# Maxima matmuls issued by twos behind one wait for two buffers, and two key tiles weighed back to back

## The chip, the cores and the metric

The kernel runs on one core of a Trainium2 chip. The metric is the device time of one execution in microseconds, as the median of several runs. The engines are TensorE (PE in the rows, its weight loads PEld), VectorE (DVE), ScalarE (ACT), GpSimd (POOL) and SyncE (SP), whose queue issues most transfers.

## The reference

A residual stream `x` of 2048 tokens by 128 channels passes a recurrent mixer, a feed-forward block, a latent causal attention and a second feed-forward block. Each feed-forward block contains a full (not causal) attention of 16 heads with 8 channels each, and then a top-2 mixture of 8 experts. The three attentions are what the change touches:

```python
scores = jnp.einsum('bqhd,bkhd->bhqk', q, k) / jnp.sqrt(jnp.float32(Dh))
attn = jax.nn.softmax(scores, axis=-1)
ctx = jnp.einsum('bhqk,bkhd->bqhd', attn, v).reshape(Bb, Ss, Dd)
...
attn = jnp.where(causal[None, None], attn, -jnp.inf)
attn = jax.nn.softmax(attn, axis=-1)
y_lat = jnp.einsum('bhqk,bkl->bhql', attn, c_kv)
```

In the kernel every name of the first feed-forward block begins with F, of the causal attention with L, of the second block with H.

## The kernel before, in words

`attention` is called three times, twice with `causal=False` (F, H) and once with `causal=True` (L). For each head the softmax needs the greatest score of each query ahead of the exponentials, so scores are formed twice.

The **maxima** pass multiplies a query tile of 128 by 512 keys (`item` on PE, L596 for plain ones; L589 for blocks of the three query tiles in `PAIRED_TILES`, for which sums and differences of two keys are used). It writes one of three PSUM buffers `mps` (`MSLOTS = 3`, Fm in the rows). DVE reduces each buffer to one column (L761, or L757 for the paired blocks) and counts `max_free` up, which gives the buffer back. After the last block of a half `a` of the queries, DVE takes the total maximum (L769), POOL splits it in three bf16 parts, PE transposes it (the item "turn", L582), and DVE and POOL bring it into extra rows of `qa`. A head has 52 maxima blocks and two turns.

The **score** pass (`score`, L536) goes over the 16 key tiles for each of the two halves of 1024 queries, two matmuls of 512 columns each, into one of two buffers `sps` (Fs). ACT takes the exponential of all 1024 columns (L684) into a ring of four tiles `prob`. Six entries per head of F and H are not scores but differences for the paired blocks (`differences`, L550), which ACT takes the absolute value of (L667).

The **weighing** (`weigh`, L568) multiplies the exponentials of one key tile by its values in 8 matmul records of 32x256 in float32, onto four column groups of the array; the rows print two weighings that follow one another as x16. The list `weigh_after` says after which score a key tile is weighed.

The contraction of scores and maxima is 60 rows, so each stands in one of two row groups of the array (`r`, rows 0 or 64 on). The first score matmul of an entry has group 0, the second group 1.

The order on every engine is written out ahead: `entries` is the list of scores and differences of a head (38 entries for F and H, 24 for L), and `shared` puts the maxima of the list `FLAT` ahead of the entries, by costs. Below, entry 4 means the fifth in this list, and [m m] S stands for two maxima and then the two matmuls of a score (D for differences, T for the turn, W for a weighing). PE executes this in order: a wait for `max_free` also holds up the scores and weighings behind it. Before the change every maxima matmul waits by itself, for the item three ahead of it:

```python
if not (isinstance(c, int) and c <= MSLOTS):
    pe.wait_ge(max_free, c - MSLOTS)
```

DVE does the maxima in the same order, and once per head, ahead of the maxima of entry 19 (of 12 in L), the division of the head before (`divide`, a reciprocal L774 and a product L777).

Of the kernel before, what the change touches and what calls it, by code (L numbers as in the profile page):

```python
# [20 lines left out]
MSLOTS = 3  # L21
# [30 lines left out]
GROUPS = 2  # L52
# [38 lines left out]
def attention(nc, name, xT, wq, wk, wv, consts, out_yT, causal):  # L91
# [200 lines left out]
    NSCORE = [len(items) for items in SCORES]  # L292
    KTS = [8, 16] if causal else [NT, NT]
    NS, NK = sum(NSCORE), sum(KTS)
    LAST_ITEM = [{block[0]: n for n, item in enumerate(items) for block in item} for items in SCORES]
# [5 lines left out]
    def maxima_plan(a, paired):  # L301

        return [(t, kb, "pair" if t in paired else min(BANK, keys(8 * a + t) - kb * BANK)) for t in range(8)
                for kb in range(NB // 2 if t in paired else NB) if kb * BANK < keys(8 * a + t)]

    MAXES = [maxima_plan(a, PAIRED) for a in range(2)]
    FIRST = maxima_plan(0, range(8)) if PAIRED else MAXES[0]
    BEFORE = 4
    PM = len(MAXES[0]) + len(MAXES[1]) + 2
    FLAT = ([(0, 0, j) for j in range(BEFORE)] + [(-1, 1, "turn")] + [(0, 0, j) for j in range(BEFORE, len(MAXES[0]))]  # L310
            + [(0, 1, j) for j in range(BEFORE)] + [(0, 0, "turn")] + [(0, 1, j) for j in range(BEFORE, len(MAXES[1]))])
    PLACE = {(a, j): (n if d == 0 else n + PM) for n, (d, a, j) in enumerate(FLAT)}

    def max_cost(a, j):
        if j == "turn":
            return 250
        return 680 if MAXES[a][j][2] == "pair" else 110 + MAXES[a][j][2]

    spent = np.cumsum([0] + [max_cost(a, j) for _, a, j in FLAT] * 2)

    def score_cost(entry):
        if entry[0] == "pair":
            return 990
        item = SCORES[entry[1]][entry[2]]
        return 120 + 0.85 * (item[-1][2] - item[0][1] if len(item) == 1 or item[0][0] == item[-1][0]
                             else HALF - item[0][1] + item[-1][2])

    def shared(entries):

        at = np.cumsum([0] + [score_cost(e) for e in entries])  # L330
        at = at / at[-1] * spent[PM]
        starts = [0, at[entries.index(("score", 1, 0))]]
        lead = next(n for n in range(PM + BEFORE + 2)
                    if all(spent[PLACE[a, "turn"] + 1] - spent[n] + MARGIN <= starts[a] for a in range(2)))
        assert PLACE[0, "turn"] < lead
        upto = [int(np.searchsorted(spent - spent[lead], x)) - lead for x in at[1:]]
        upto[-1] = PM
        return lead, [[FLAT[(lead + n) % PM][1:] + (FLAT[(lead + n) % PM][0] + (lead + n) // PM,) for n in range(a, b)]
                      for a, b in zip([0] + upto, upto)]

    MARGIN = 4100 if causal else 5200
    entries = [("score", a, n) for a in range(2) for n in range(NSCORE[a])]
    for a in range(2):
        for t in PAIRED:
            _, share = shared(entries)
            j = next(j for j, x in enumerate(MAXES[a]) if x[0] == t)
            used, ahead = next((c, found[2]) for c, items in enumerate(share) for found in items if found[:2] == (a, j))
            before = [e for e in entries if e[0] == "score"]
            place = sum(e[0] == "score" for e in entries[:used]) - 3
            if place < 0:  # L350
                place, ahead = place + NS, ahead + 1
            entries.insert(entries.index(before[place]), ("pair", a, t, ahead))
    LEAD, share = shared(entries)
    NC = len(entries)
    assert sum(len(s) for s in share) == PM and NC % 2 == 0
# [10 lines left out]
    else:  # L366
        start += [("item", 0, 0, j) for j in range(len(FIRST))]
    start += [("item", 0, a, j) for d, a, j in FLAT[PLACE[1, 0]:LEAD]]

# [20 lines left out]
    def count(h, a, j):  # L390

        if isinstance(h, int):
            return item_at[h, a, j]
        return h * PM + item_at[1, a, j] - PM

    def item_slot(h, u, a, j):

        return (item_at[h, a, j] if isinstance(h, int) else item_at[1, a, j] + (u - 1) * PM) % MSLOTS
# [23 lines left out]
    KEPT_BACK = 3  # L422
    weigh_after = [[] for _ in range(NS)]
    for a in range(2):
        for kt in range(KTS[a]):
            n = max(LAST_ITEM[a][kt] + 2, KEPT_BACK) + a * NSCORE[0]
            weigh_after[n % NS].append((a, kt, -(n // NS)))
    for found in weigh_after:
        found.sort(key=lambda x: x[2])
# [1 line left out]
    with heads as ctx:  # L431
# [15 lines left out]
        max_free = sem("max_free")  # L447
# [8 lines left out]
        with nc.Block() as block:  # L456
# [59 lines left out]
            def _(pe):  # L516
                def masked(out, mask, r):

                    for i in range(2):
                        last = nc.tensor.matmul(out, mask[64 * r:64 * r + 64, i, :], ident2[64 * r:64 * r + 64, i, :],  # L520
                                                start=False, stop=(i == 1))
                    return last
# [50 lines left out]
                def item(h, u, a, j):  # L573

                    s = u % SLOTS
                    c = count(h, a, j)
                    out = mps[item_slot(h, u, a, j)]
                    if not (isinstance(c, int) and c <= MSLOTS):
                        pe.wait_ge(max_free, c - MSLOTS)
                    if j == "turn":  # L580
                        pe.wait_ge(top_split, 2 * h + a + 1)
                        nc.tensor.transpose(out[:, 0:P // 2].bitcast(BF16), topp[:, :, :, :].rearrange("p r a t -> p (r a t)"),  # L582
                                            ident_bf[:, :]).then_inc(max_in, 1)
                        return
                    t, kb, n = (FIRST if isinstance(h, int) and h == 0 and a == 0 else MAXES[a])[j]
                    qt = 8 * a + t
                    if n == "pair":
                        rows = slice(64 * kb, 64 * kb + ROWS)
                        nc.tensor.matmul(out[:, :], qa[rows, s, qt * P:(qt + 1) * P], pairs[rows, s, BANK:2 * BANK],  # L589
                                         start=True, stop=True).then_inc(max_in, 1)  # L590
                        return
                    r = PLACE[a, j] % GROUPS
                    rows = slice(64 * r, 64 * r + ROWS)
                    lo = kb * BANK
                    diag = causal and lo + n == (qt + 1) * P
                    m = nc.tensor.matmul(out[:, 0:n], qa[rows, s, qt * P:(qt + 1) * P],  # L596
                                         ka[rows, s, lo:lo + n], start=True, stop=not diag)
                    if diag:
                        m = masked(out[:, n - P:n], mask2_qk, r)
                    m.then_inc(max_in, 1)  # L600
# [3 lines left out]
                for step in start:  # L604
                    if step[0] == "entry":
                        differences(0, 0, step[2][1], step[2][2])
                    else:
                        if not k_waited and (not PAIRED or step[2] == 1):
                            pe.wait_ge(k_loaded[0], K_LOADS)
                            k_waited = True  # L610
                        item(0, 0, step[2], step[3])
# [1144 lines left out]
def build(nc, a, table, out):  # L1756
# [7 lines left out]
    with ExitStack() as ctx:  # L1764
# [104 lines left out]
        def feed_forward(name, fill=(None, None)):  # L1869

            normalize(nc, name + "N1", x, n1, None, consts, fill=fill[0])
            normalize(nc, name + "N2", n1, n2, main, consts, col["ln1_g"], col["ln1_b"], fill=fill[1])
            attention(nc, name, main, G["Wq"], G["Wk"], G["Wv"], consts, yT, causal=False)
            project_add(nc, name + "O", yT, G["Wo"], n1, n1, consts)
            normalize(nc, name + "N3", n1, n2, main, consts, col["ln2_g"], col["ln2_b"])
            experts(nc, name + "E", main, G["Wg"], ffn_in["W1"], col["b1"], ffn_in["W2"], col["b2"], yT, consts)
            project_add(nc, name + "X", yT, None, x, x, consts, also=n1)
# [5 lines left out]
        with ExitStack() as mla:  # L1883
            wq, wk, wv = (mla.enter_context(nc.sbuf_tensor("mla_" + n, [C, C], F32)) for n in ("q", "k", "v"))
            latent_weights(nc, M, consts, wq, wk, wv)
            normalize(nc, "N4", x, n1, main, consts)
            attention(nc, "L", main, wq, wk, wv, consts, yT, causal=True)
# [32 lines left out]
```

## Time and profile before

| | us |
|---|---|
| median of 3 runs | 2999.33 (2994.53 to 3003.95) |
| the profiled execution | 3007.16 |
| its span | 3005.1 |
| PE, DVE, ACT busy | 2679.2, 1942.2, 1879.1 |
| granted TensorE clock, mean | 0.915 |

The span is what the engines' rows cover; the execution's own time has 2 us more around it. A busy time is the union of an engine's instructions. A matmul's record is longer than the time by which it holds up the next one, so what one costs is read from start to start.

### The profile page before, as it was taken

The numbers are of one execution on the slowest core, as the hardware profiler recorded it, in microseconds if no ns is written. First come the engines' busy times: TensorE is split into PE (matmuls) and PEld (weight loads), VectorE is DVE, ScalarE is ACT, GpSimd is POOL, SyncE is SP. The second block draws the span as 40 slices with busy tenths as digits, with TensorE's granted clock in tenths as the row PEclk, the third lists the DMA queues.
The fourth block names the chain that finished last, engine by engine and source line by source line (L and its number), as shares of the span: only waits on it lengthen the run. The fifth ranks groups of instructions, "written<-read, shape, count | busy, mean of one in ns | idle before, by whom it ended". The sixth has DMA issues, their size and how long they took to land. (4 is left out here: it accounts for less than half of the span.)

```text
span 3005.1 us, 63409 instructions
## 1 busy us (share of the span) xinstructions
PE 2679.2 (89%) x21001; PEld 1136.9 (38%) x21001; DVE 1942.2 (65%) x4035; ACT 1879.1 (63%) x2273; POOL 399.6 (13%) x662
## 2 busy tenths in 40 slices
PE   6788875999999997999599999958999999997998
PEld 2688872222222222444334344422222222223443
DVE  5544447888788884322488778747888888883222
ACT  4222213999889897343256556546999989895432
POOL 1322203111111110000012111101111111110000
PEclk9888866999999999899789999977999999997999
DMA  1000003111111111111111111113111111111211
GB/s 45 1 0 0 0 0 109 36 46 41 35 42 46 43 39 34 64 63 42 67 45 54 48 48 54 45 39 121 34 38 45 46 47 38 36 43 37 71 63 35
DMA packets 93520, 130.71 MB, mean 43 GB/s; under 512 B 17969, under 2 KB 60940, under 8 KB 90828
## 3 DMA queue, kind: packets, MB, share of 16 engines
q1 hardware_dynamic: 85909, 116.73, 12.6%
q10 hardware_dynamic: 7344, 10.32, 1.0%
q8 instruction: 182, 2.98, 0.4%
q14 instruction: 85, 0.69, 0.1%
HBM read 90.28 MB, written 23.89 MB: 38 GB/s over the span
## 5 line engine op out<-in xcount | busy, mean ns | idle before, releaser
L684 ACT ACTIVATE Fprob<-Fs 128x1024 f32<-128x1024 f32 x512 | 507.6, 1032 | 47.5 <-PE Fs L536 35.5
L684 ACT ACTIVATE Hprob<-Hs 128x1024 f32<-128x1024 f32 x512 | 508.1, 1031 | 41.7 <-PE Hs L536 29.2
L761 DVE TENSOR_REDUCE Lmaxes<-Lm 128x1 f32<-128x512 f32 (+3 forms) x640 | 354.5, 604 | 97.2 <-PE Lm L520 62.9
L761 DVE TENSOR_REDUCE Fmaxes<-Fm 128x1 f32<-128x512 f32 x620 | 386.7, 682 | 37.6 <-PE Fm L596 31.7
L761 DVE TENSOR_REDUCE Hmaxes<-Hm 128x1 f32<-128x512 f32 x620 | 387.0, 682 | 31.4 <-PE Hm L596 30.1
L684 ACT ACTIVATE Lprob<-Ls 128x1024 f32<-128x1024 f32 (+7 forms) x384 | 293.7, 778 | 170.9 <-PE Ls L536 105.5
L568 PE MATMUL Fo<-Fprob,Fvh 128*32 128x256 f32 x4096 | 324.9, 395 | 0.3 <-ACT Fprob L684 0.3
L568 PE MATMUL Ho<-Hprob,Hvh 128*32 128x256 f32 x4096 | 323.0, 393 | 0.3 <-ACT Hprob L684 0.3
L536 PE MATMUL Fs<-Fqa,ka 60*128 60x512 bf16 x1024 | 257.0, 388 | 1.6 <-ACT Fprob L684 1.6
L536 PE MATMUL Hs<-Hqa,ka 60*128 60x512 bf16 x1024 | 255.7, 386 | 1.5 <-ACT Hprob L684 1.5
L596 PE MATMUL Lm<-ka,Lqa 60*128 60x512 bf16 (+3 forms) x640 | 190.7, 375 | 31.9 <-issue 10.9
L596 PE MATMUL Fm<-ka,Fqa 60*128 60x512 bf16 x620 | 196.4, 398 | 22.8 <-DVE Fmaxes L761 11.0
L568 PE MATMUL Lo<-Lprob,Lvh 128*32 128x256 f32 (+1 forms) x2688 | 216.1, 355 | 0.7 <-issue 0.7
L596 PE MATMUL Hm<-ka,Hqa 60*128 60x512 bf16 x620 | 194.4, 395 | 21.8 <-DVE Hmaxes L761 9.4
L757 DVE CUSTOM_DVE_ANT_0 Fm<-Fm,Fsize 128x512 f32<-128x512 f32 x202 | 139.1, 706 | 65.0 <-ACT Fprob L684 45.4
L757 DVE CUSTOM_DVE_ANT_0 Hm<-Hm,Hsize 128x512 f32<-128x512 f32 x202 | 139.1, 706 | 64.1 <-ACT Hprob L684 43.3
L536 PE MATMUL Ls<-Lqa,ka 60*128 60x512 bf16 (+3 forms) x640 | 164.1, 358 | 2.0 <-ACT Lprob L684 2.0
L1033 ACT ACTIVATE FEhid<-FEh,FEb1p 128x512 f32<-128x512 f32 x128 | 87.7, 687 | 124.4 <-PE FEh L988 123.7
L1033 ACT ACTIVATE HEhid<-HEh,HEb1p 128x512 f32<-128x512 f32 x128 | 87.7, 687 | 124.4 <-PE HEh L988 123.7
L568 PEld LDWEIGHTS Fo<-Fprob,Fvh 128*32 128x32 f32 x4096 | 85.4, 109 | 178.8 <-issue 160.6
L568 PEld LDWEIGHTS Ho<-Hprob,Hvh 128*32 128x32 f32 x4096 | 85.1, 108 | 177.3 <-issue 158.7
L1097 DVE SCALAR_TENSOR_TENSOR FEpart<-FEy,cols,FEwb 128x512 f32<-128x512 f32 x32 | 24.0, 751 | 160.0 <-PE FEy L999 152.9
(445 smaller groups left out, 3937.1 us busy)
## 6 DMA issues: line engine op xcount, KB each, us to landing
FEwb<-FE_weights SPq DMA_DIRECT2D x8, 1024.0 KB, 5.8
HEwb<-HE_weights SPq DMA_DIRECT2D x8, 1024.0 KB
Fvh<-vstack SPq DMA_DIRECT2D x17, 256.0 KB, 2.5
Lvh<-vstack SPq DMA_DIRECT2D x17, 256.0 KB, 2.5
Hvh<-vstack SPq DMA_DIRECT2D x17, 256.0 KB, 2.5
FEw<-in_L_ffn_W SPq DMA_DIRECT2D x16, 256.0 KB, 2.9
HEw<-in_L_ffn_W SPq DMA_DIRECT2D x16, 256.0 KB
Fqa<-F_qparts SPq DMA_DIRECT2D x34, 96.0 KB
```

What stands on the lines that cost most here:

```text
L536: last = nc.tensor.matmul(into[:, o:o + q1 - q0], ka[rows, s, kt * P:(kt + 1) * P], qa[rows, s, a * HALF + q0:a * HALF + q1], start=True, ...
L568: last = nc.tensor.matmul(ops[VW * g:VW * (g + 1), j * P:2 * P], vh[:, s, kt * VW:(kt + 1) * VW], p[:, j:2, g * P:(g + 1) * P], start=(kt ...
L596: m = nc.tensor.matmul(out[:, 0:n], qa[rows, s, qt * P:(qt + 1) * P], ka[rows, s, lo:lo + n], start=True, stop=not diag)
L684: nc.scalar.activation(prob[:, :, :].rearrange("p k q -> p (k q)")[:, lo:hi], sps[entry_slot(h, "score", a, n)][:, o:o + hi - lo], ACT.Exp ...
L757: nc.vector.tensor_tensor_reduce(src[:, :], src[:, :], size[:, pair_at[key] % 2, kb * BANK:(kb + 1) * BANK], 0.5, LOWEST, ALU.add, ALU.max ...
L761: nc.vector.reduce_max(maxes[:, a, t, kb:kb + 1], src[:, 0:n], AX.X).then_inc(max_free, 1)
L1033: nc.scalar.activation(hid[:, k % 2, f, :], hps[f][:, :], ACT.Gelu_apprx_tanh, bias=b1p[:, (k // NB) * FC + f:(k // NB) * FC + f + 1])\
L1097: nc.vector.scalar_tensor_tensor(out=part[:, k % 2, :], in0=yps[k % YSLOTS][:, :], scalar=b2T[:, bass.ds(i * 2 + u, 1)], in1=wb[:, u, cols ...
```

## The change

Three things. First, `SECONDS` holds the places in `FLAT` of each second maximum of two, and `shared` no longer lets an entry begin between the two. Their row group is now the parity of `j`, so that the first has group 0 and the second group 1. Second, only the first of two waits, and for one item more: for two free buffers instead of one. A turn waits as before. Both hold for all three attentions. Third, in F and H an even key tile is weighed after the same score as the odd tile behind it.

```diff
+    runs = [BEFORE, len(MAXES[0]) - BEFORE + BEFORE, len(MAXES[1]) - BEFORE]
+    assert all(n % 2 == 0 for n in runs)
+    SECONDS = {sum(runs[:k]) + k + i for k in range(3) for i in range(1, runs[k], 2)}
...
-                    if all(spent[PLACE[a, "turn"] + 1] - spent[n] + MARGIN <= starts[a] for a in range(2)))
+                    if n % PM not in SECONDS and all(spent[PLACE[a, "turn"] + 1] - spent[n] + MARGIN <= starts[a] for a in range(2)))
...
+        upto = [n - ((lead + n) % PM in SECONDS) for n in upto]
...
-            n = max(LAST_ITEM[a][kt] + 2, KEPT_BACK) + a * NSCORE[0]
+            n = max(LAST_ITEM[a][kt if causal else kt | 1] + 2, KEPT_BACK) + a * NSCORE[0]
...
-                    if not (isinstance(c, int) and c <= MSLOTS):
-                        pe.wait_ge(max_free, c - MSLOTS)
+                    first = j == "turn" or j % 2 == 0
+                    need = c - MSLOTS + (1 if first and j != "turn" else 0)
+                    if first and not (isinstance(need, int) and need <= 0):
+                        pe.wait_ge(max_free, need)
...
-                    r = PLACE[a, j] % GROUPS
+                    r = j % GROUPS
```

On PE, in the program of the second head of F, entries 3 to 6 stand before the change as follows (Fm0 to Fm2 are the three maxima buffers, Fs0 and Fs1 the two score buffers, Fo the output of the weighing).

```order
L596 MATMUL Fm2<-ka,Fqa 128x512 [waits Fmax_free]
L536 MATMUL Fs1<-Fqa,ka 128x512 [waits Fexpd]
L536 MATMUL Fs1<-Fqa,ka 128x512
L596 MATMUL Fm0<-ka,Fqa 128x512 [waits Fmax_free]
L596 MATMUL Fm1<-ka,Fqa 128x512 [waits Fmax_free]
L536 MATMUL Fs0<-Fqa,ka 128x512 [waits Fexpd]
L536 MATMUL Fs0<-Fqa,ka 128x512
L568 MATMUL Fo<-Fprob,Fvh 32x256 [waits Fout_sb,Fexpd,Fv_loaded1]
L568 MATMUL Fo<-Fprob,Fvh 32x256 x3
L568 MATMUL Fo<-Fprob,Fvh 32x256 [waits Fexpd]
L568 MATMUL Fo<-Fprob,Fvh 32x256 x3
L589 MATMUL Fm2<-pairs,Fqa 128x512 [waits Fmax_free]
```

The same place after the change, again on PE from entry 3 on.

```order
L602 MATMUL Fm1<-ka,Fqa 128x512 [waits Fmax_free]
L602 MATMUL Fm2<-ka,Fqa 128x512
L540 MATMUL Fs1<-Fqa,ka 128x512 [waits Fexpd]
L540 MATMUL Fs1<-Fqa,ka 128x512
L602 MATMUL Fm0<-ka,Fqa 128x512 [waits Fmax_free]
L602 MATMUL Fm1<-ka,Fqa 128x512
L540 MATMUL Fs0<-Fqa,ka 128x512 [waits Fexpd]
L540 MATMUL Fs0<-Fqa,ka 128x512
L572 MATMUL Fo<-Fprob,Fvh 32x256 [waits Fout_sb,Fexpd,Fv_loaded1]
L572 MATMUL Fo<-Fprob,Fvh 32x256 x3
L572 MATMUL Fo<-Fprob,Fvh 32x256 [waits Fexpd]
L572 MATMUL Fo<-Fprob,Fvh 32x256 x3
```

Entry 3 has got a second maximum, and the first of entry 4 now waits until Fm0 and Fm1 are both free, with only one score between it and the two maxima before.

Around a turn (entries 12 and 13 of the same head) PE had this before the change.

```order
L596 MATMUL Fm2<-ka,Fqa 128x512 [waits Fmax_free]
L582 MATMUL Fm0<-ident_bf,topp 128x128 [waits Ftop_split,Fmax_free]
L536 MATMUL Fs0<-Fqa,ka 128x512 [waits Fexpd]
L536 MATMUL Fs0<-Fqa,ka 128x512
L568 MATMUL Fo<-Fprob,Fvh 32x256 [waits Fexpd]
L568 MATMUL Fo<-Fprob,Fvh 32x256 x3
L589 MATMUL Fm1<-pairs,Fqa 128x512 [waits Fmax_free]
L589 MATMUL Fm2<-pairs,Fqa 128x512 [waits Fmax_free]
L550 MATMUL Fs1<-pairs,Fqa 128x512 [waits Fexpd]
L550 MATMUL Fs1<-pairs,Fqa 128x512
```

After the change PE has this there.

```order
L602 MATMUL Fm1<-ka,Fqa 128x512 [waits Fmax_free]
L602 MATMUL Fm2<-ka,Fqa 128x512
L588 MATMUL Fm0<-ident_bf,topp 128x128 [waits Ftop_split,Fmax_free]
L540 MATMUL Fs0<-Fqa,ka 128x512 [waits Fexpd]
L540 MATMUL Fs0<-Fqa,ka 128x512
L595 MATMUL Fm1<-pairs,Fqa 128x512 [waits Fmax_free]
L595 MATMUL Fm2<-pairs,Fqa 128x512
L554 MATMUL Fs1<-pairs,Fqa 128x512 [waits Fexpd]
L554 MATMUL Fs1<-pairs,Fqa 128x512
```

The weighing between the turn and the next maxima has moved away, and those maxima need Fm1 and Fm2 back, which the two maxima ahead of the turn have just filled.

The whole list of a head of F or H reads after the change: 24 of the 38 entries have two maxima, 2 have two maxima and a turn, 12 have none (before: 22 entries had one item and 16 two). Two maxima stand in both of two neighbouring entries without a weighing between them at entries 3 and 4, 9 and 10, 15 and 16, 22 and 23, 28 and 29, 34 and 35; a turn stands between two blocks of two at entries 12 to 13 and 31 to 32.

## Rows read from the trace of the kernel before

**Rows 1.** The page: span, and busy time of each engine.

```profile
span 3005.1 us, 63409 instructions
PE 2679.2 (89%) x21001; PEld 1136.9 (38%) x21001; DVE 1942.2 (65%) x4035; ACT 1879.1 (63%) x2273; POOL 399.6 (13%) x662
```

**Rows 2.** Busy time by stage: F, then L (stretch, length, PE, PEld, DVE, ACT, POOL, clock).

```profile
500.00:1186.00 686.00, 653.76 (x6176) 181.66 (x6176) 553.69 (x1119) 610.18 (x646) 91.68 (x192) 0.96 0.15 43
1510.00:1995.00 485.00, 453.95 (x4974) 192.91 (x4973) 369.00 (x740) 300.64 (x417) 88.77 (x186) 0.95 0.17 49
```

**Rows 3.** Timeline of PE, entries 4 to 13 of a head (start, duration).

```profile
819.08 1.07 PE L568 MATMUL Fo<-Fprob,Fvh 128*32 128x256 f32 x16
820.08 0.39 PE L589 MATMUL Fm<-pairs,Fqa 60*128 60x512 bf16 x1
...
820.61 0.64 PE L568 MATMUL Fo<-Fprob,Fvh 128*32 128x256 f32 x8
821.19 0.39 PE L589 MATMUL Fm<-pairs,Fqa 60*128 60x512 bf16 x1
...
822.29 0.39 PE L596 MATMUL Fm<-ka,Fqa 60*128 60x512 bf16 x2
822.51 0.38 PE L536 MATMUL Fs<-Fqa,ka 60*128 60x512 bf16 x2
822.82 0.64 PE L568 MATMUL Fo<-Fprob,Fvh 128*32 128x256 f32 x8
...
827.14 0.39 PE L596 MATMUL Fm<-ka,Fqa 60*128 60x512 bf16 x1
...
827.94 0.64 PE L568 MATMUL Fo<-Fprob,Fvh 128*32 128x256 f32 x8
```

**Rows 4.** Timeline of PE, the same head, entries 20 to 21, then entry 4.

```profile
835.62 0.60 PE L550 MATMUL Fs<-pairs,Fqa 60*128 60x512 bf16 x2
836.65 0.39 PE L596 MATMUL Fm<-ka,Fqa 60*128 60x512 bf16 x1 [0.43 <-DVE Fmaxes L761]
837.25 0.39 PE L596 MATMUL Fm<-ka,Fqa 60*128 60x512 bf16 x1 [0.21 <-DVE Fmaxes L761]
837.33 0.52 PE L536 MATMUL Fs<-Fqa,ka 60*128 60x512 bf16 x2
837.78 0.64 PE L568 MATMUL Fo<-Fprob,Fvh 128*32 128x256 f32 x8
...
858.97 0.41 PE L536 MATMUL Fs<-Fqa,ka 60*128 60x512 bf16 x2
859.34 1.07 PE L568 MATMUL Fo<-Fprob,Fvh 128*32 128x256 f32 x16
```

**Rows 5.** Timeline of DVE, the same head.

```profile
822.71 1.89 DVE L761 TENSOR_REDUCE Fmaxes<-Fm 128x1 f32<-128x512 f32 x3 [0.17 <-PE Fm L596]
834.63 0.95 DVE L774 RECIPROCAL Fsums<-Fsums 128x128 f32<-128x128 f32 x1
835.91 4.87 DVE L761 TENSOR_REDUCE Fmaxes<-Fm 128x1 f32<-128x512 f32 x8
```

**Rows 6.** Timeline of ACT, the same head.

```profile
837.89 1.02 ACT L684 ACTIVATE Fprob<-Fs 128x1024 f32<-128x1024 f32 x1 [0.61 <-PE Fs L536]
856.98 1.02 ACT L667 ACTIVATE Fsize<-Fs 128x1024 f32<-128x1024 f32 x1
857.89 1.02 ACT L684 ACTIVATE Fprob<-Fs 128x1024 f32<-128x1024 f32 x1
```

**Rows 7.** Timeline of PE in L: entries 11, 15, and 3 of the next head.

```profile
1712.31 1.07 PE L568 MATMUL Lo<-Lprob,Lvh 128*32 128x256 f32 x16
1718.26 0.39 PE L596 MATMUL Lm<-ka,Lqa 60*128 60x512 bf16 x1 [0.21 <-DVE Lmaxes L761]
1731.79 1.07 PE L568 MATMUL Lo<-Lprob,Lvh 128*32 128x256 f32 x16
```

**Rows 8.** Timeline of PE in another head of F, entries 4, 19 and 23.

```profile
752.24 1.07 PE L568 MATMUL Fo<-Fprob,Fvh 128*32 128x256 f32 x16
770.37 0.72 PE L596 MATMUL Fm<-ka,Fqa 60*128 60x512 bf16 x2 [2.42 <-issue]
778.04 1.84 PE L568 MATMUL Fo<-Fprob,Fvh 128*32 128x256 f32 x16
```

## The prediction, made before the changed kernel ran

> **What bounds the kernel now.** The page first: PE is busy 2679.2 of 3005.1 us, DVE and ACT some 1900 [rows 1]. Then busy time by stage: in F 653.8 of 686 us, in L 454 of 485 [rows 2]; H repeats F. Then the timeline of PE, for how a head is spent. One head of F runs from the doubled weighing at 819.08 to the same one at 859.34 [rows 3, 4]: 40.26 us. Its parts, from start to start:
> - [m] S then W: 820.08 to 820.61, 0.53 [rows 3]. [m m] S then W: 822.29 to 822.82, also 0.53. The matmuls of row groups 0 and 1 run side by side, so three cost as much as four: two slots of 0.22 (822.29 to 822.51) and 0.09 before the weighing.
> - one weighing 0.58 (820.61 to 821.19), two back to back 1.00 (819.08 to 820.08) [rows 3].
> - a turn: 827.14 to 827.94 is 0.80, so 0.27 over the 0.53 [rows 3].
>
> The order gives 28 entries with one weighing, 2 with two and 8 with none: 28 x (0.53 + 0.58) + 2 x (0.53 + 1.00) + 8 x 0.44 + 2 x 0.27 = 38.2. So 2.1 of the 40.3 us are waits, and PE's own work sets the pace. The largest wait is after the division: 835.62 to 837.78 is 2.16 where 0.97 would do, so 1.2 [rows 4]. ACT's instructions follow each other at 0.91 (856.98, 857.89) [rows 6]: 38 x 0.91 and two short copies are 35.1, its floor. DVE's follow at (4.87 - 0.68) / 7 = 0.60 (0.68 being the last one's own length, 1.89 - 2 x 0.605) [rows 5]: 52 of them, turns and the division are some 33.5. Both would allow a faster PE.
>
> **The change, part by part.** *Slots.* Every entry with one or two items costs two slots, one with none costs one. Before, all 38 have items: 76 slots. After, 26 have and 12 have none: 64 slots. That is 12 x 0.22 = -2.6 us a head.
> *Weighings.* 16 doubled ones at 1.00 with 16 times 0.09 ahead of them, 17.4, for 28 x 0.67 + 2 x 1.09 = 20.9: -3.5. PE's own work after is 64 x 0.22 + 17.4 + 0.54 = 32.1.
> The Trainium skill (TensorEngine Tiling (Array Packing), "Key Properties") says that a change of tiling mode drains the array; this trace agrees, since 2 x 0.58 - 1.00 = 0.16 and 0.09 are what one fewer change each way gives back.
>
> *The wait for two buffers.* This is what speaks against the change. After a block of two is issued at 0, DVE starts on it at 0.42 (822.29 on PE, 822.71 on DVE [rows 3, 5]). Its first buffer comes back 0.74 after DVE's start (835.91 on DVE, 836.65 on PE [rows 4, 5]), so the next two may go at 1.16 at the earliest. Before, a third buffer was free at once. Where two neighbouring entries both have [m m] and only a score between them, PE is there after 0.22 + 0.22 = 0.44 and waits 0.72. There are six such places: 6 x 0.72 = 4.3. Behind a turn the next two need the *second* buffer of the block before: 0.42 + 0.60 + 0.74 = 1.76, and PE is there after 0.44 + 0.27 = 0.71: 1.05, twice, 2.1. With the division: DVE starts on entry 18's block 0.60 after its issue (I take 0.18 more than 0.42 for paired blocks, whose DVE instruction has a second wait), two of them at 0.63, the division 834.63 to 835.91 = 1.28 [rows 5], and 0.74: entry 21 may go at 3.88. PE is there at 0.22 + 0.22 + 0.09 + 1.00, then 0.44, then 0.22 and a 0.23 of ACT's (next): 2.42. Wait 1.46, for 1.2 before.
> *ACT.* A score may overwrite its buffer 1.02 + 0.06 after the start of the exponential two back (857.89, 858.97 [rows 4, 6]). An exponential starts 0.04 after its scores' end (837.33 + 0.52, 837.89 [rows 4, 6]). Entry 6's exponential starts 0.91 after its scores, queued behind entry 5's. So entry 8 may go at 0.91 + 1.08 = 1.99, and PE is there after 0.22 + 0.09 + 1.00 + 0.22 + 0.22 = 1.75: 0.24. Walked through the list, this comes at entries 8, 11, 20, 27, 30 and 1, 0.13 to 0.24 each: 1.2. Entry 2 waits 0.27 for DVE, whose block of entry 0 follows that of entry 37. Elsewhere a doubled weighing between two blocks covers the 1.16.
> Sum of the waits: 4.3 + 2.1 + 1.5 + 1.2 + 0.3 = 9.4. A head is 32.1 + 9.4 = 41.5 for 40.3: **+1.2 us, times 32 heads +38 us.** The saving of 6.1 is there, and 7.3 of new waits stand against it. Least: the six and the two places and the old 1.2, nothing of ACT: 39.7, so -18 us over 32 heads. Most: DVE is 0.2 late at each of the nine places besides: +96.
>
> *L.* Its weighings stay single, and a weighing of 0.58 and a score stand between most blocks, with DVE at 2 x 0.60 a block keeping the pace. A head runs some 28 us, 1712.31 to 1731.79 being entries 11 to 3 [rows 7]. Two blocks stand close in entries 0, 2 to 3, 10 to 11 and 15. With the short reduces of masked tiles I take 0.3 to 0.6 each, of which entry 15 pays 0.21 already (1718.26 [rows 7]), and a single maximum fewer at the turns gives 0.5 back. I take +1.0 a head, +16 us; bounds 0 and four times 0.72 less 0.5, 2.4, +38.
>
> Loop bodies, transfers and everything outside the attentions stay as they are. Together +54. The profiled execution took 3007.2, 8 more than the median of the runs; on the median the sum is 2999.3 + 54 = **3053 us**.
>
> **The rivals.**
> *Faster.* The waits overlap, so that each pays for the others: ACT's 1.2 and entry 2's 0.3 vanish, the division's stays at 1.2, and L gains its 0.5. That is the least case on the median: 2999 - 18 - 8 = 2973, and up to 2990 where only some vanish. It decides where the new waits are under 6.1 a head. For it: a wait at one place gives DVE or ACT time to catch up. Against: the 4.3 and 2.1 hold even if DVE is idle when its block comes. Chance 0.13.
> *No change.* The new waits equal the saving to within 0.28 us a head (9 us over 32): 2990 to 3008. Between the two. Chance 0.1.
> *The clock falls.* After a stop of 2.42 us (770.37) the doubled weighing at 778.04 took 1.84 instead of 1.07 [rows 8], which is the lower of the two levels. Entries 4 to 23 took 25.8 there (752.24, 778.04), for 20.5 elsewhere; 2.4 of it is the stop, so some 2.9 is the clock. If the new waits brought that once in two heads: 16 x 2.9 = +46, 3100. Against: after waits of 1.2 in all at entry 21 the next weighing ran at full clock (0.64 [rows 4]), and the longest new one is 1.5. Chance 0.08.
> The Trainium skill (TensorE: Matmul & The Clock Gate, "A second HAM failure mode: psum-queue depth-cycling") describes a kernel that cycles through PSUM banks with short idle times between groups, and whose clock swung between its levels for that. By that rule the time would be that of this rival; the trace does not bear it out so far, its short waits in a head being at full clock.
> *The forecast*, chance 0.69: 3010 to 3090.
>
> **How the numbers follow.** A measurement of this kernel tells about 0.3%, 9 us. Slower: 0.69 + 0.08 = 0.77; same 0.1; faster 0.13. The range for 8 in 10 leaves out the faster rival and most of the clock's: 2998 to 3090.
>
> **What would show it.** In the changed profile: a head of F, from entry 4's weighing to the next head's, near 41.5; weighings as x16 throughout, 1.00 plus 0.09 each; at entries 4, 10, 16, 23, 29, 35 a second block 1.16 after the first, with PE's idle time ended by DVE; 1.76 behind a turn; ACT idle some 6 us a head, each time ended by PE. PE's busy time falls by over 100 us in F and H while the span rises. It would be wrong if blocks of two came closer than 1.16 (DVE's buffer back sooner), if the doubled weighings cost more than 1.00, or if the clock row shows other than 0.96 in the stages.

## The result, and the profile after

| | before | after |
|---|---|---|
| median, us (4 runs each, in turn on one chip) | 3000.36 (2994.53 to 3003.95) | 3087.74 (3084.94 to 3092.16) |
| profiled execution, its span | 3007.16, 3005.1 | 3087.75, 3085.7 |
| head of F, steady | 40.26 | 42.01 |

The change makes the kernel slower: the ratio is 1.0294, 95% interval 1.0274 to 1.0315, or +87 us. The spans differ by 80.6; the profiled execution of before lay 7 above its median, that of after on it. The steady heads of before repeat to 0.01 us, so the 7 us lie elsewhere. A part is in L, which took 467.6 us from first to last weighing in that profile and 464.8 to 465.2 in e2, e8, e10 and e11 below, where L is unchanged. Small gains are therefore read from the medians and from the steady heads, not from the spans.

The page of the changed kernel first, for [rows 1].

```profile
span 3085.7 us, 62593 instructions
PE 2500.9 (81%) x21001; PEld 1146.5 (37%) x21001; DVE 1939.5 (63%) x4035; ACT 1883.2 (61%) x2273; POOL 400.8 (13%) x662
```

PE is busy 178 us less for the same 21001 matmuls, and the span is 81 us longer. DVE and ACT do what they did. Then busy time by stage, F and L, for [rows 2] (same columns, stretches as long as the stages now are).

```profile
500.00:1215.00 715.00, 577.90 (x6172) 192.64 (x6170) 553.13 (x1118) 611.25 (x646) 92.02 (x192) 0.96 0.14 41
1540.00:2045.00 505.00, 432.11 (x4983) 184.59 (x4980) 370.40 (x744) 301.00 (x417) 89.12 (x186) 0.95 0.16 47
```

The clock column is 0.96 and 0.95, as before. PE now stands idle for 137 us of F's 715, where it was 32 of 686. From first to last weighing F grew from 652.7 to 682.8 (+30), L from 467 to 481 (+14), H from 646 to 673 (+27). What is left of the 81 lies almost wholly between the stages: F's last weighing to L's first +5.8, L's last to H's first +2.9. A steady head of F or H is 1.75 longer, and 32 of them make 56 of the 57 us of F and H. Three of the fifteen heads of F are long in both kernels (46 us before, 48 after): they hold a stop like that of [rows 8] and the lower clock behind it.

The timeline of PE in the changed kernel, entries 19 (713.77), 20, 21 (716.18), 22 and 23 (718.89), and the turn at entry 31 (727.56) further down (start, duration, what ended the idle time before it).

```profile
712.76 1.07 PE L572 MATMUL Fo<-Fprob,Fvh 128*32 128x256 f32 x16
713.77 0.39 PE L602 MATMUL Fm<-ka,Fqa 60*128 60x512 bf16 x2
713.99 0.38 PE L540 MATMUL Fs<-Fqa,ka 60*128 60x512 bf16 x2
714.44 0.39 PE L554 MATMUL Fs<-pairs,Fqa 60*128 60x512 bf16 x2
716.18 0.39 PE L602 MATMUL Fm<-ka,Fqa 60*128 60x512 bf16 x2 [1.36 <-DVE Fmaxes L767]
...
716.72 1.07 PE L572 MATMUL Fo<-Fprob,Fvh 128*32 128x256 f32 x16
717.72 0.39 PE L602 MATMUL Fm<-ka,Fqa 60*128 60x512 bf16 x2
717.95 0.38 PE L540 MATMUL Fs<-Fqa,ka 60*128 60x512 bf16 x2
718.89 0.39 PE L602 MATMUL Fm<-ka,Fqa 60*128 60x512 bf16 x2 [0.57 <-DVE Fmaxes L767]
...
727.23 0.39 PE L602 MATMUL Fm<-ka,Fqa 60*128 60x512 bf16 x2
727.56 0.23 PE L588 MATMUL Fm<-ident_bf,topp 128*128 128x128 bf16 x1
...
729.00 0.39 PE L595 MATMUL Fm<-pairs,Fqa 60*128 60x512 bf16 x2 [0.90 <-DVE Fmaxes L767]
...
754.77 1.07 PE L572 MATMUL Fo<-Fprob,Fvh 128*32 128x256 f32 x16
```

Weighings are x16 throughout, 1.00 from start to start (712.76, 713.77). Second blocks come 1.17 after the first (717.72, 718.89; forecast 1.16), 1.77 behind a turn (727.23, 729.00; forecast 1.76), and the cycle with the division takes 3.96 (712.76, 716.72), of which 1.36 are one wait. Compare [rows 3]: there no wait stands between 819.08 and 827.94.

The waits in the changed kernel, 600 to 1180 us (engine, its instruction, what it waited for: sum, times, longest).

```profile
PEld Fm L602 <- DVE Fmaxes L767: 137.0, 156, 2.2
PE Fm L602 <- DVE Fmaxes L767: 66.9, 95, 1.8
PE Fm L595 <- DVE Fmaxes L767: 24.2, 27, 0.9
ACT Fprob L690 <- PE Fs L540: 49.8, 107, 3.6
```

Nearly all of PE's idle time is ended by the reduce on DVE. PEld, the weight loads, waits with PE and is not to be added. ACT waits for PE's scores 50 us here, 107 times, where it was 32 us, 53 times, in the same stretch of the kernel before.

### The profile page after: what moved, and what is told of

Its sections match the earlier page's. It is cut to its first block and busy times, and to the rows that moved or that the text cites. A ratio compares the mean times of both kernels' runs of the same rounds, so it can differ in the third digit from the quotient of the medians.

```text
span 3085.7 us, 62593 instructions
## 1 busy us (share of the span) xinstructions
PE 2500.9 (81%) x21001; PEld 1146.5 (37%) x21001; DVE 1939.5 (63%) x4035; ACT 1883.2 (61%) x2273; POOL 400.8 (13%) x662
## 5 line engine op out<-in xcount | busy, mean ns | idle before, releaser
L572 PE MATMUL Fo<-Fprob,Fvh 128*32 128x256 f32 x4096 | 280.1, 392 | 0.2 <-ACT Fprob L690 0.2
L572 PE MATMUL Ho<-Hprob,Hvh 128*32 128x256 f32 x4096 | 276.8, 388 | 0.1
L540 PE MATMUL Fs<-Fqa,ka 60*128 60x512 bf16 x1024 | 198.8, 389 | 8.1 <-ACT Fprob L690 5.4
L540 PE MATMUL Hs<-Hqa,ka 60*128 60x512 bf16 x1024 | 197.1, 385 | 8.9 <-ACT Hprob L690 6.0
L602 PE MATMUL Fm<-ka,Fqa 60*128 60x512 bf16 x620 | 124.5, 398 | 90.5 <-DVE Fmaxes L767 76.1
L602 PE MATMUL Lm<-ka,Lqa 60*128 60x512 bf16 (+3 forms) x640 | 130.8, 374 | 79.2 <-DVE Lmaxes L767 60.1
L602 PE MATMUL Hm<-ka,Hqa 60*128 60x512 bf16 x620 | 123.8, 396 | 84.2 <-DVE Hmaxes L767 71.5
L572 PEld LDWEIGHTS Fo<-Fprob,Fvh 128*32 128x32 f32 x4096 | 108.2, 110 | 134.0 <-issue 74.4
L572 PEld LDWEIGHTS Ho<-Hprob,Hvh 128*32 128x32 f32 x4096 | 107.6, 110 | 129.6 <-issue 69.4
L540 PE MATMUL Ls<-Lqa,ka 60*128 60x512 bf16 (+3 forms) x640 | 145.4, 357 | 2.3 <-ACT Lprob L690 2.3
```

What stands on the lines that cost most here:

```text
L540: last = nc.tensor.matmul(into[:, o:o + q1 - q0], ka[rows, s, kt * P:(kt + 1) * P], qa[rows, s, a * HALF + q0:a * HALF + q1], start=True, ...
L572: last = nc.tensor.matmul(ops[VW * g:VW * (g + 1), j * P:2 * P], vh[:, s, kt * VW:(kt + 1) * VW], p[:, j:2, g * P:(g + 1) * P], start=(kt ...
```

## The experiments

Each was timed in turn with the kernel before on the same chip. The ratio is to that kernel. A head is one of F, from its doubled weighing to the same one of the next head.

| kernel | median | ratio, 95% | head |
|---|---|---|---|
| e1_single_waits | 3073.77 | 1.0245 (1.0228 to 1.0263) | 41.98 |
| e2_weigh_only | 2997.68 | 0.9989 (0.9979 to 1.0000) | 39.95 |
| e3_blocks_only | 3112.00 | 1.0374 (1.0356 to 1.0391) | 42.67 |
| e4_wait_only | 3199.20 | 1.0677 (1.0652 to 1.0701) | 44.26 |
| e5_after_short_reduce | 2987.34 | 0.9962 (0.9948 to 0.9976) | 40.30 |
| e6_before_short_reduce | 2933.69 | 0.9779 (0.9756 to 0.9802) | 39.22 |
| e7_causal_as_before | 3066.06 | 1.0219 (1.0200 to 1.0239) | 42.00 |
| e8_division_at_13 | 2991.94 | 0.9983 (0.9970 to 0.9996) | 39.84 |
| e9_weigh_short_reduce | 2925.31 | 0.9761 (0.9741 to 0.9780) | 39.00 |
| e10_hybrid | 2982.91 | 0.9946 (0.9928 to 0.9965) | 39.57 |
| e11_hybrid_division | 2972.35 | 0.9909 (0.9887 to 0.9931) | 39.35 |
| e12_after_hybrid | 3059.11 | 1.0203 (1.0184 to 1.0221) | 41.24 |

The kernel before had medians of 2999.39 beside e1 to e4, 2998.15 beside e5 to e8, 2998.07 beside e9 to e12.

### e1: the changed kernel, each maximum waiting by itself again

```diff
-                    first = j == "turn" or j % 2 == 0
-                    need = c - MSLOTS + (1 if first and j != "turn" else 0)
-                    if first and not (isinstance(need, int) and need <= 0):
-                        pe.wait_ge(max_free, need)
+                    if not (isinstance(c, int) and c <= MSLOTS):
+                        pe.wait_ge(max_free, c - MSLOTS)
```

> The changed kernel with every maximum waiting by itself for the item three ahead, as before the change; places, row groups and doubled weighings stay changed. Theory A (as predicted: the wait of the first of two for two free buffers is the cost, 4.3 us of it at six places and 2.1 at the turns of each head): most of the 6.4 us a head goes, and ACT's pace bounds it, so a head of F falls from 42.0 to about 37 and the time from 3088 to about 2930. Theory B (the place is the cost: the second of two needs the same buffer back at the same moment, 1.16 us after the block before, whoever waits, and it is the placing of four maxima around one score, with 0.44 us of PE's work between, that makes PE stand): a head stays at 41.5 to 42.2 and the time at 3075 to 3095.

Timeline of PE in this kernel, at one place with two neighbouring blocks (entries 28 and 29) and then at a turn.

```profile
725.77 0.39 PE L600 MATMUL Fm<-ka,Fqa 60*128 60x512 bf16 x2
725.99 0.38 PE L554 MATMUL Fs<-pairs,Fqa 60*128 60x512 bf16 x2
726.21 0.38 PE L600 MATMUL Fm<-ka,Fqa 60*128 60x512 bf16 x1
726.94 0.39 PE L600 MATMUL Fm<-ka,Fqa 60*128 60x512 bf16 x1 [0.35 <-DVE Fmaxes L765]
...
729.14 0.23 PE L586 MATMUL Fm<-ident_bf,topp 128*128 128x128 bf16 x1
...
729.99 0.39 PE L593 MATMUL Fm<-pairs,Fqa 60*128 60x512 bf16 x1 [0.30 <-DVE Fmaxes L765]
730.59 0.39 PE L593 MATMUL Fm<-pairs,Fqa 60*128 60x512 bf16 x1 [0.21 <-DVE Fmaxes L765]
```

The first maximum of the second block does go at once (726.21). But the second one needs the buffer that the first would have waited for, and goes 1.17 after the block before (725.77, 726.94): the same moment. The score stands behind it on PE either way. So the heads are as long as in the changed kernel (41.98, 42.01). The cost in the heads is that of two blocks with only a score between, on three buffers; the wait for two is not its cause. What this kernel gains lies outside the steady heads: of 8.7 us lost between the stages 8.1 are back (F's last weighing to L's first 342.7, L's last to H's first 95.3, against 341.9 and 95.5 before). By the medians it is 14 us faster, by the profiled executions 8.6 (3079.20 for 3087.75): its profiled one lay 5.4 above its median, so the 8.1 are nearly all that the traces show.

### e2, e3, e4: one part at a time, on the kernel before

e2 takes the weighing line alone, e3 everything but that line, e4 the wait for two alone (the second maximum of two doesn't wait) with all places as before.

```diff
e2, on the kernel before
-            n = max(LAST_ITEM[a][kt] + 2, KEPT_BACK) + a * NSCORE[0]
+            n = max(LAST_ITEM[a][kt if causal else kt | 1] + 2, KEPT_BACK) + a * NSCORE[0]
e3, on the changed kernel: that line taken back
e4, on the kernel before
-                    if not (isinstance(c, int) and c <= MSLOTS):
-                        pe.wait_ge(max_free, c - MSLOTS)
+                    first = j == "turn" or j % 2 == 0
+                    need = c - MSLOTS + (1 if first and j != "turn" else 0)
+                    if first and not (isinstance(need, int) and need <= 0):
+                        pe.wait_ge(max_free, need)
```

> The kernel before with the doubled weighings of F and H alone; maxima stay spread by ones and twos and wait by themselves. PE's own work of a head falls from 38.2 to 38.2 - 3.5 = 34.7, under ACT's 35.1, so both theories expect some gain. Theory A: nearly all of it, head 38, time 2930. Theory B: single and double entries now stand around one score too, so part is lost to DVE: three maxima in two entries need 1.8 us of DVE for 1.97 of PE; head 38.5 to 39.5, time 2945 to 2975. A rival C (the doubled weighing by itself is what costs, since ACT gets no score for 1.3 us): head 41 or more, time 3025 or more.

> The changed kernel with single weighings as before: blocks of two, one wait for two buffers, in all three attentions. PE's own work of a head 38.2 - 2.6 = 35.6. Theory B: a weighing between two entries puts 1.11 us between two blocks where DVE needs 1.16, so the 4.3 shrinks to under 0.5 and the turns' 2.1 to 0.8; head about 38.8, 32 x -1.5 = -48 us in F and H, +14 in L's heads and +8 where an attention starts: 2975. Theory A: a wait for two of three buffers hurts wherever it stands: head 40 or more, time 3010 or more.

> The kernel before, and only the first of two maxima waits, for two free buffers, the second not at all; places as before, so the second often stands an entry later. Theory A: the first waits longer at each block, +0.2 to 0.5 us at ten places a head or more, over 48 heads: +60 us or more. Theory B: with a weighing between most entries the buffers are long back; +0 to +15 us.

e2: no change, and all three expectations missed. PE has some 3.5 us a head less to do, and the head is 0.3 shorter. The weighings now come in cycles of two or three entries; those of two take 1.97, as PE's own work makes them, those of three 3.05 to 3.3, and 4.09 where the division falls into one, where PE's own work is some 2.4. e9 and e12 ask what holds them.

e3: 113 us slower, at the figure of A, which e1 rules out as the reason. B had 2975, and the step that failed there was mine: I had a weighing between all neighbouring blocks, and between entries 3 and 4, 9 and 10, 22 and 23, 28 and 29 there is none. The places cost more without doubled weighings than with them, since score and doubled weighing between two blocks (0.44 + 0.09 + 1.00 = 1.53) cover the 1.17 with room, and with a single one (1.11) they don't. Timeline of PE in e3, a paired block and the next.

```profile
819.84 0.39 PE L595 MATMUL Fm<-pairs,Fqa 60*128 60x512 bf16 x2
820.06 0.38 PE L540 MATMUL Fs<-Fqa,ka 60*128 60x512 bf16 x2
820.37 0.64 PE L572 MATMUL Fo<-Fprob,Fvh 128*32 128x256 f32 x8
821.31 0.39 PE L602 MATMUL Fm<-ka,Fqa 60*128 60x512 bf16 x2 [0.30 <-DVE Fmaxes L763]
```

Behind a paired block even score and single weighing together don't reach: 1.47 (819.84, 821.31).

e4: 200 us slower, the costliest of all. A was right here and B wrong. Where the two maxima of a pair stand in different entries, the first waits for a buffer that only the second needs, and a score that could have run stands behind it. Timeline of PE in e4.

```profile
1102.92 0.39 PE L598 MATMUL Fm<-ka,Fqa 60*128 60x512 bf16 x2
1103.15 0.38 PE L536 MATMUL Fs<-Fqa,ka 60*128 60x512 bf16 x2
1103.46 0.64 PE L568 MATMUL Fo<-Fprob,Fvh 128*32 128x256 f32 x8
1105.09 0.39 PE L598 MATMUL Fm<-ka,Fqa 60*128 60x512 bf16 x1 [0.99 <-DVE Fmaxes L763]
```

Part of the 200 us is TensorE's clock. In this kernel it also falls inside heads, where PE had only short waits behind it: here 0.98 and 0.51 us, and then a weighing that lasts 1.08 where one takes 0.64. Timeline of PE in e4.

```profile
681.27 0.39 PE L598 MATMUL Fm<-ka,Fqa 60*128 60x512 bf16 x1 [0.98 <-DVE Fmaxes L763]
...
682.46 0.39 PE L598 MATMUL Fm<-ka,Fqa 60*128 60x512 bf16 x1 [0.51 <-DVE Fmaxes L763]
...
683.12 1.08 PE L568 MATMUL Fo<-Fprob,Fvh 128*32 128x256 f32 x8
```

The granted clock was 0.50 from 683 to 686 us, and 1.00 in the 23 us before and the 74 behind. From first to last weighing of the three stages it stood at the lower level for some 150 us in e4's trace, and for 75 in that of before; L alone has 41 of the difference. At half the clock 75 us of it can cost 37 at most (an estimate), of the 186 by which the spans differ. The steady heads, at full clock, cost 32 x 4.0 = 128.

So the wait for two costs nothing in a head where the two maxima stand together, and most where they don't. The three parts alone are 0, +113 and +200 us, the whole +87: they don't add.

### e5, e6: DVE's maxima made cheap, on either kernel

```diff
-                        nc.vector.reduce_max(maxes[:, a, t, kb:kb + 1], src[:, 0:n], AX.X).then_inc(max_free, 1)
+                        nc.vector.reduce_max(maxes[:, a, t, kb:kb + 1], src[:, 0:n // 2], AX.X).then_inc(max_free, 1)
```

> The changed kernel, but each plain maximum reduces only the first half of its columns (the other half of the keys is left out of the maximum), so that one takes DVE about 0.27 us less. Theory B' (with two blocks around one score PE stands until DVE is through; DVE's length at the nine places is the price): the 0.72 becomes 0.45, the turn's 1.05 becomes 0.5, the division's 1.5 becomes 1.3, so a head of F falls from 42.0 to about 38.7 and the time to about 2960, level with the kernel before under the same edit. Rival C (ACT starves behind the doubled weighing, DVE is not the pace): a head at 41 or more, 3050 or more.

> The kernel before with the same halved reductions. PE's own 38.2 us a head set the pace there, and only its 2.1 of waits can shrink: head about 39.6, L some 0.5 a head less, time 2965 to 2980 by both theories. It is the reference for the run on the changed kernel.

Timeline of PE in e5: two blocks, and then a cycle of three entries.

```profile
712.94 0.39 PE L602 MATMUL Fm<-ka,Fqa 60*128 60x512 bf16 x2
713.17 0.38 PE L540 MATMUL Fs<-Fqa,ka 60*128 60x512 bf16 x2
713.85 0.39 PE L602 MATMUL Fm<-ka,Fqa 60*128 60x512 bf16 x2 [0.30 <-DVE Fmaxes L767]
...
730.65 0.39 PE L602 MATMUL Fm<-ka,Fqa 60*128 60x512 bf16 x2
731.47 0.39 PE L540 MATMUL Fs<-Fqa,ka 60*128 60x512 bf16 x2 [0.43 <-ACT Fprob L690]
731.79 1.07 PE L572 MATMUL Fo<-Fprob,Fvh 128*32 128x256 f32 x16
```

The blocks follow at 0.91 instead of 1.17, so DVE did set them. The changed kernel gains 100 us and the one before 64; DVE's release of the buffers is worth more to the changed kernel, as it should be. But the gain is less than I had forecast (2987 for 2960), and with the short reduces the changed kernel is still 54 us behind. e6 missed too, the other way: 2934 where 2965 to 2980 was expected. Its trace shows where: L took 433 us from first to last weighing instead of 468, while 8 us had been expected there, and F and H together lost 34. In the changed kernel L lost 33 as well, F and H 60. So it is F and H in which the change made DVE's release dearer; in L it bounds both kernels alike. Some cycles kept their length, now with a wait that ACT ends (731.47): a second cause, hidden behind the first.

### e7: the causal attention as before

```diff
-    SECONDS = {...}
+    SECONDS = set() if causal else {...}
```

(With the wait and the row group of the maxima as before for L too.)

> The changed kernel with L exactly as before the change (places, waits and row groups), so that only F and H are changed. From the trace: L's heads cost 14.3 us more after the change and L's start 5.8. Expected 3088 - 20 = 3068 if the stages add up; 3088 or more if what L loses is only shifted from elsewhere.

22 us of the 87 are L's and its start (expected: 20), and the stages add up.

### e8: the division six entries earlier, on the kernel before

```diff
-                        if c == NC // 2 and not first:
+                        if c == (NC // 2 if causal else 13) and not first:
```

> The kernel before, with the division of F and H moved from entry 19 to entry 13, ahead of the two paired maxima behind the turn, where DVE stands 0.8 us in the trace. If the division's wait is what the timeline says (1.2 us at entry 21), 0.5 us of it is left there: -0.7 a head, -22 us. If PE's place in the list does not matter and the 1.28 us of DVE work only moves: -5 to +5.

It gained 6 us for the 22 expected, hardly more than the 5 that the rival allowed. But the head is 0.4 shorter in the trace, as the first theory has it in kind: the wait of 1.2 at entry 21 became one of 0.43 at another place. Why 0.4 a head and not 0.7 was not traced.

### e9: doubled weighings and short reduces, on the kernel before

The edits of e2 and of e5 together. Theory D: in a cycle of three entries the third score needs the buffer of the first, so the cycle can't be shorter than 1.00 (weighing) + 0.22 (maxima) + 0.43 (until ACT starts) + 1.08 (exponential and release) + 0.32 (until the weighing) = 3.05, whatever DVE does.

> The kernel before with doubled weighings in F and H (as in the run that had them alone) and each plain maximum reducing only half of its columns (the rest of the keys is left out of the maximum). Theory D (with three entries between two doubled weighings, six times a head, the third score needs the buffer of the first, which ACT gives back 1.08 us after its exponential begins: 0.43 + 1.08 and what PE does around it make 3.05 us, whatever DVE does): 6 x 3.05 + 10 x 1.97 and the division's rest, a head of 38.4 for 39.95, with L 15 us less, 2935. Theory B' (DVE alone keeps the doubled weighing from paying): head about 36, 2860.

2925, nearest to D's figure, though the head is 39.0 for D's 38.4. With DVE cheap, doubling the weighings brought 8 us over e6 where PE's own work fell by some 100, and cycles of three took 3.05 (most of them, and none less), 3.31 with a turn in them, and 3.55 with the division. The rows show the wait that does it in one of them (timeline of PE in e9, a turn between).

```profile
709.45 0.39 PE L536 MATMUL Fs<-Fqa,ka 60*128 60x512 bf16 x2
...
710.96 0.39 PE L536 MATMUL Fs<-Fqa,ka 60*128 60x512 bf16 x2 [0.40 <-ACT Fprob L684]
711.28 1.07 PE L568 MATMUL Fo<-Fprob,Fvh 128*32 128x256 f32 x16
```

From the first score to the third, which needs its buffer, it is 1.51 (709.45, 710.96): D's 0.43 + 1.08. In e2 the same floor takes some 3.8 us of the 5.3 that PE waits in a head (six cycles at 0.64 over their own work). The rest, some 1.5, is still DVE's: the 4.09 of the division's cycle, and two cycles of 3.31.

### e10, e11, e12: doubled weighings only where two entries stand between

```diff
+    scored_at = [c for c, e in enumerate(entries) if e[0] == "score"]
+    def two_in_a_row(a, kt):
+        n = a * NSCORE[0] + (kt | 1) + 2
+        return not causal and scored_at[n % NS] - scored_at[(n - 2) % NS] in (2, 2 - NC)
...
-            n = max(LAST_ITEM[a][kt] + 2, KEPT_BACK) + a * NSCORE[0]
+            n = max(LAST_ITEM[a][kt | 1 if two_in_a_row(a, kt) else kt] + 2, KEPT_BACK) + a * NSCORE[0]
```

e10 has it on the kernel before, e11 with e8's edit besides, e12 on the changed kernel.

> The kernel before with the doubled weighing only where two entries stand between it and the next (10 a head), single weighings where a difference entry makes three. Maxima as before. Theory D: no chain over the two score buffers is left; PE's own work is 38.2 - 8 x 0.25 = 36.2 and the old 2.1 of waits and some of DVE's at the doubled ones come on top: head 39.0, -1.2 x 32, 2962. If DVE alone decides: no better than the doubled weighing everywhere, 2998.

> The same and the division of F and H at entry 13, which gave 0.4 us a head on the kernel before: another -13 us, 2950.

> The changed kernel with single weighings where three entries stand between two. PE's own work rises by 8 x 0.25 = 2 us a head. If ACT's chain sets the 3.05 of such a cycle and DVE's is shorter: head 41, 3055. If DVE's time for two blocks stands there as well (1.17 to the second block, then 0.53 + 0.58 + 0.31 + 0.58 = 3.17): head 42 to 42.5, 3085 to 3105.

e12: doubling fewer weighings makes the changed kernel 29 us *faster*, though PE's own work grows. The total is what D expects, and the other theory had no gain. Entry by entry the trace agrees only in part. Of the 0.77 that a head is shorter, 0.43 is gained at entries 1 and 2, where the changed kernel waits for ACT. Another 0.6 is gained at the division (entries 19 to 22) and behind a turn (13 to 15), because a single weighing now runs inside a wait for DVE. And 0.25 is lost at the two cycles where D had a gain as well but DVE's 1.17 stands too. So e12 speaks for D less than its total does; e9 is the evidence. e10 gains 15 us and e11 26 us over the kernel before, less than the 36 and 48 expected, with the right sign and order. Head by head they are 0.7 and 0.9 shorter than [rows 3, 4], where e10 had been expected at 1.2. e11, at 2972.35, is faster than both kernels, by 0.9% of the kernel before. Why the medians gained less than 32 times the heads was not separated.

## Why the prediction was right, and where it was not

**The direction and the range held**: 3087.7 for 3053, with 2998 to 3090 given. But it lies 2 us inside the range's upper end, and the size was short: +54 was forecast and +87 measured. On the spans, +81, the missing 27 are 18 in the steady heads of F and H and 9 between the stages, less 2 in L, and 2 elsewhere; the rest of the 87 is the profile of before, 7 above its median. That the range held is in part luck, since it had been left wide for waits inside the heads, not for these.

**The saving on PE is real.** Its own work a head was forecast to fall from 38.2 to 32.1; PE's busy time fell by 178 us.

**The new waits were forecast at 9.4 a head and are 42.01 - 32.1 = 9.9.** The blocks' 1.17 and 1.77 are right to 0.01, the division's cycle to 0.08. Two terms were off. Entry 2 was put at 0.3 for DVE alone; it costs 0.35 more, since its score also needs the buffer whose exponential ACT has not ended (the row at 736.95 below). With 0.08 of the division and some hundredths elsewhere a head is +1.75, not +1.2: over 32 heads 56 us instead of 38.

Timeline of PE in the changed kernel, entries 1 and 2.

```profile
735.23 0.39 PE L602 MATMUL Fm<-ka,Fqa 60*128 60x512 bf16 x2
...
735.90 0.39 PE L554 MATMUL Fs<-pairs,Fqa 60*128 60x512 bf16 x2
736.40 0.39 PE L602 MATMUL Fm<-ka,Fqa 60*128 60x512 bf16 x2
736.95 0.39 PE L540 MATMUL Fs<-Fqa,ka 60*128 60x512 bf16 x2 [0.16 <-ACT Fprob L690]
737.27 1.07 PE L572 MATMUL Fo<-Fprob,Fvh 128*32 128x256 f32 x16
```

**L** was forecast at +16 and took +14 (+17 if before's L is taken at the 465 of the four kernels that share it). What I had at nothing, "Loop bodies, transfers and everything outside the attentions stay as they are", did not hold between the stages: +8.7 us. There PE issues maxima alone, at the lower of its two clock levels (0.52 granted from 1540 to 1565 us), and a block must wait for two buffers with nothing else to issue. Timeline of PE in the changed kernel there.

```profile
1542.47 0.61 PE L602 MATMUL Lm<-ka,Lqa 60*128 60x512 bf16 x2 [0.57 <-DVE Lmaxes L767]
1543.86 0.60 PE L602 MATMUL Lm<-ka,Lqa 60*128 60x512 bf16 x2 [0.78 <-DVE Lmaxes L767]
```

A block of two comes every 1.39 us, where the kernel before issued a maximum every 0.6 or less and kept DVE busy for 9.96 of the 10 us from 1500 on. e1, in which each waits by itself, has this time back.

**The step that failed as a cause** is the one under "The wait for two buffers": "This is what speaks against the change… Before, a third buffer was free at once." The number was right, the reason was not. With single waits (e1) the heads are unchanged: four maxima with one score among them need four buffers, and the last of the four waits for the same release whoever waits for it. What costs is where the maxima stand. The two-buffer wait costs only where blocks are issued with nothing between, some 8 us of the 87 between the stages, and it would cost 200 at the old places (e4).

**Under it lay a second limit**, which the prediction had as "ACT. 1.2": with doubled weighings a cycle of three entries that begins with maxima is bound to 3.05 by two score buffers and ACT's exponential. Where no maxima stand ahead of its first entry the same sum gives 2.83; the changed kernel has one such cycle a head, at 2.93, and e5 has it at 2.83 (724.08, 726.91). e9 shows the limit, and the cycle of e5 that stays at 3.05 (728.74, 731.79) agrees. It takes most of what the doubled weighings alone would bring (e2).

**The rivals.** *Faster* and *no change* fell: the waits don't overlap, since each follows from a release after its own block. *The clock falls* fell: 0.96 in F, 0.95 in L, as before, and the weighings in a head are 1.07 long as before, with some 9.9 us of short waits a head, the longest 1.36 in the rows shown. In F's and H's heads its clock falls only behind stops of 2.5 us and more, as it does in the kernel before behind stops of 2.1 to 2.4. In e4, though, the clock fell inside heads, behind waits of 0.98 and 0.51, with only 44.3 - 38.2 = 6.1 us of waits a head, and e3 has two such falls in H (at 2385 and 2432 us). So short waits can bring the rival's clock, and that the changed kernel kept its own is a result of this kernel and no rule; what sets the two apart was not tested. The Trainium skill (TensorE: Matmul & The Clock Gate, "A second HAM failure mode: psum-queue depth-cycling") tells of a kernel whose clock went up and down for short idle times between its groups of matmuls. e4's trace agrees with it (0.50 granted from 683 to 686 us), the changed kernel's does not.

**What stays open**: why e8, e10 and e11 gained some 16 to 22 us less than forecast, most of it in heads that are longer than expected (39.57 for 39.0 in e10); why the clock falls inside e4's heads and not in those of the changed kernel, which wait more; and whether a fourth maxima buffer would pay for the blocks, which wasn't tried.

## What to carry to other kernels

On an engine that issues in order, ask of each burst when its *last* item gets its buffer, and what stands behind it: moving the wait within the burst changes nothing as long as the burst stands together, moving the burst does. Merging small jobs to save switches on the bound engine pays only where the merged cycle still fits the consumers' two-buffer chain; here two entries between doubled weighings fit (1.97) and three did not (3.05 for a work of 2.4). And count the time at the starts of the stages, where an engine has nothing else to issue. Last, read a total entry by entry before it is taken as evidence: e12's fitted the theory, and a part of it came from elsewhere.

## What the runs showed that was not expected

An early wait is the costliest of the edits: +200 us in e4, with no instruction added. Some of it, 37 us at most, is a clock that fell inside heads too, in the row shown behind a wait of under 1 us. Parts that cost +113 and +200 alone make +87 with the rest. At the lower clock a block of two took 1.39 from start to start instead of 1.17, though DVE's reduces last the same 0.60: the 0.2 is PE's matmul (0.61 for 0.39) in the chain of block, reduce, block.
